# Attention by batch instead of by head pair, with layer norms and gate logits of other batches between its steps, and the norm's root as a power on GpSimd

### Which function is being tuned?

```python
def _layernorm(x, axis=-1, eps=1e-05):
    m = jnp.mean(x, axis=axis, keepdims=True)
    v = jnp.var(x, axis=axis, keepdims=True)
    return (x - m) / jnp.sqrt(v + eps)
...
# layer 0, cross attention: 16 heads of 64 (layer 1: 4 heads of 64, bias bo)
scores = jnp.einsum('bhqd,bhkd->bhqk', q, k) * SCALE
attn = jax.nn.softmax(scores, axis=-1)
out = jnp.einsum('bhqk,bhkd->bhqd', attn, v)
return out @ w_out + b_out
...
# layer 0, mixture of experts on single tokens: the gate's logits, then top 2 of 8
logits = jnp.einsum('bsd,de->bse', input, Wg)
probs = jax.nn.softmax(logits, axis=-1)
top_vals, top_idx = jax.lax.top_k(probs, TOP_K)
```

### What was edited?

The two attentions go batch by batch, with all pairs of a batch one after another, and the loop over pairs is written out. All weights of an attention are loaded ahead of it and stay in SBUF; the token experts' first weights are loaded beside the first eight units. Norms of batches 0 to 2 of a stage run between the attention steps of later batches, as does the norm of batch 3 of the stage before; the gate's logits of batches 0 to 2 are computed there too. In hyena the projections out and the transposes of norms 0 and 1 stand between the inverse transforms. The square root and the reciprocal of a norm, an operation on ScalarE and one on VectorE, become an addition and a power of -0.5 on GpSimd.

```diff
+        at_w = c(8, 6, P)
         at_wout = c(8, D)
-        at_w = c(6, P)
...
-        def over_pairs(eng, pairs, steps):
-
-            steps(0, range(32), True, False)
-            with eng.Fori(1, pairs) as i:
-                steps(i, range(32), False, False)
-            steps(pairs, range(TAIL), False, True)
+        def last_add(pairs, b):
+
+            return 8 * (pairs * (b + 1) + 2)
...
+        def norms_due(n, pairs):
+
+            return {0: (n - 1, 3)} | {last_add(pairs, b): (n, b) for b in range(B - 1)}
...
@@ attention_sync: the weights, once for all pairs
+                sp.dma_start(at_w[:, w0 + cuts[j]:w0 + cuts[j + 1]], I[f"at{n}_w"][:, cuts[j]:cuts[j + 1]]).then_inc(s("w"), 16)
...
+                if n == 1 and u < E8:
+                    sp.dma_start(mo_w1[:, u], I["mo_w1"][:, u]).then_inc(S["mo", "w"], 16)
...
@@ attention_gpsimd
+                if st - 5 in due:
+                    stage, b = due[st - 5]
+                    norm_root(gp, 4 * b, NT * stage + 4 * b, 4 * stage + b)
...
-        def norm_apply(v, t0, r0):
-            v.wait_ge(s("sqrt"), r0 + 1)
-            v.reciprocal(ln_rstd[:, t0:t0 + 4], ln_std[:, t0:t0 + 4]).then_inc(s("rstd"), 1)
-            v.wait_ge(s("rstd"), r0 + 1)
+        def norm_root(gp, t0, c0, r0):
...
+            gp.wait_ge(s("aggr"), c0 + 4)
+            gp.tensor_tensor(ln_var[:, t0:t0 + 4], ln_mv[:, t0:t0 + 4, 1], eps_col[:, :], ALU.add).then_inc(s("rstd"), 1)
+            gp.wait_ge(s("rstd"), 2 * r0 + 1)
+            gp.tensor_tensor(ln_rstd[:, t0:t0 + 4], ln_var[:, t0:t0 + 4], half_col[:, :], ALU.pow).then_inc(s("rstd"), 1)
...
+        def norm_apply(v, t0, r0, tiles=range(4)):
+            v.wait_ge(s("rstd"), 2 * r0 + 2)
...
@@ hyena_tensor, in the loop over the last inverse transforms
-            for g in range(4):
-                pe.wait_ge(s("gated2"), 2 * g + 2)
-                project_out(pe, g, hy_gate2, hy_wout, s("outmm"), s("added"))
-                if g >= 1:
-                    norm_tensor(pe, 0, g - 1)
-            norm_tensor(pe, 0, 3)
+                            b = 2 * half + b2
+                            if b >= 1:
+                                pe.wait_ge(s("gated2"), 2 * b)
+                                project_out(pe, b - 1, hy_gate2, hy_wout, s("outmm"), s("added"))
+                            if b >= 2:
+                                norm_tensor(pe, 0, b - 2)
+            pe.wait_ge(s("gated2"), 8)
+            project_out(pe, 3, hy_gate2, hy_wout, s("outmm"), s("added"))
...
@@ attention_tensor
+                b, pair = u // pairs, u % pairs
...
-            for what in "kqv":
-                project(what, 0, 0, range(PARTS[what]))
-            pe.wait_ge(s("wout"), 16)
-            over_pairs(pe, pairs, steps)
+            project("k", 0, range(2))
+            project("v", 0, range(8))
+            norm_tensor(pe, n - 1, 2)
+            project("q", 0, range(2))
+            pe.wait_ge(s("w"), o("w") + (48 if n == 1 else 32))
+            for st in range(8 * U + TAIL):
...
+                for lead in (9, 13):
+                    if st - lead in due:
+                        stage, b = due[st - lead]
+                        hold(pe, s("add"), 2 * (st // 8 - 2) + (1 if lead == 13 else 0), o("add"))
+                        turn_pair(pe, stage, 4 * b + (2 if lead == 13 else 0), 6)
+                if n == 1 and due.get(st - 17, (0, 0))[0] == 1:
+                    b = due[st - 17][1]
+                    hold(pe, s("add"), 2 * (st // 8 - 2), o("add"))
+                    if b == 0:
+                        pe.wait_ge(S["mo", "w"], 9 * 16)
+                    gate(pe, b, 6)
...
@@ attention_scalar
+                for lead in (10, 14):
+                    if st - lead in due:
+                        stage, b = due[st - lead]
+                        feat_pair(a, stage, 4 * b + (2 if lead == 14 else 0), 6)
...
@@ attention_vector
+                if 4 <= st < 10:
+                    if st == 4:
+                        v.wait_ge(l("turn"), NT * (n - 1) + 12)
+                    add_bias(st - 4)
...
+                for j in range(4):
+                    if st - j in due:
+                        stage, b = due[st - j]
+                        t, c0 = 4 * b + j, NT * stage + 4 * b
+                        if stage == n:
+                            v.wait_ge(s("add"), o("add") + 2 * (pairs * b + pairs - 1) + 1 + j // 2)
+                        v.bn_stats(ln_stat[:, t, :], x_tok[:, t, :]).then_inc(l("stat"), 1)
+                        v.wait_ge(l("stat"), c0 + j + 1)
+                        v.bn_aggr(ln_mv[:, t, :], ln_stat[:, t, :]).then_inc(l("aggr"), 1)
+                for j in range(2):
+                    if st - 6 - j in due:
+                        stage, b = due[st - 6 - j]
+                        norm_apply(v, 4 * b, 4 * stage + b, (2 * j, 2 * j + 1))
+                if n == 1 and due.get(st - 18, (0, 0))[0] == 1:
+                    keep_logits(v, due[st - 18][1], 6)
...
@@ tokens_tensor
-            for g in range(NT // 4 + 1):
-                if g < NT // 4:
-                    norm_tensor(pe, 1, g)
...
+            norm_tensor(pe, 1, 3)
+            pe.wait_ge(S["ln", "feat"], NT + 16)
+            gate(pe, 3, 0)
...
@@ flow_tensor
-                if g >= 1:
+                if 1 <= g < 3:
                     norm_tensor(pe, 3, g - 1)
-            norm_tensor(pe, 3, 3)
...
@@ sequence_scalar; its norms' roots too go to GpSimd
-                        if b and m == 0 and ft in (3, 6):
-                            root(b - 1, 5 if ft == 3 else 6)
...
@@ main program, TensorE
-            for g in range(4):
-                norm_tensor(pe, 4, g)
+            norm_tensor(pe, 4, 3)
             sequence_tensor(pe)
```

More of the change, by code:

```diff
@@ L203, in build @@
         mo_posf = c(2, NT)
-        assert c.at <= at_end
+        assert c.at <= 12288
+        c = Carve(late_mem)
+        mo_w2 = c(E8, 4 * D)
+        mo_b2 = c(E8, D)
+        mo_x = c(2, ROW)
+        mo_xt = c(2, D)
+        mo_h = c(2, FF0)
+        mo_ht = c(2, FF0)
+        mo_y = c(2, D)
+        mo_yg = c(2, 8, D)
+        zero_row = Carve(hyena_mem, REGION - ROW)(ROW)
         mo_tei = sb("mo_tei", [P, SLOT_TILES], I32)
@@ L266, in build @@
         sems("hy", "time phi filt filtcopy proj projcopy gate2 gate2copy dft odd prodim dve dvex inv gated1 sd sdsum gated2 outmm added step")
-        sems("ln", "stat aggr sqrt rstd norm turn feat")
+        sems("ln", "stat aggr rstd norm turn feat")
         ln_done = lambda n: NT * (n + 1)
[L270 to L273, removed]
+        sems("at", "w q k v qh kh vh ql kl vl qd kd s max exp rinv pn turn ph pl av oc ot y add biased")
+        sems("mo", "fill w wlate rl logit step exp both rank place scatter x0 x1 dest xturn xt h hb hturn relu y y2 ys0 ys1 g0 g1 mix")
+        sems("fl", "w step q sig k v den recip vec col con alloc clip max smx rsum comp turn kcopy vcopy kv kvm out gated outmm added biased")
         sems("se", "w0 w1 u0 u1 step mean rl exp pick cwmm cwc hi lo h gelu y bias add affine")
-        biased = sem("biased")
         store = sem("store")
@@ L355, in stack @@
                                      at_qn[h * DH:(h + 1) * DH, part, :].bitcast(F32)).then_inc(s("qd"), 16)
[L357 to L399, removed]
@@ new lines, in attention_sync, with attention_gpsimd @@
+                if n == 1 and u == 0:
+                    sp.wait_ge(S["hy", "inv"], 16)
+                    sp.dma_start(mo_wg, I["mo_wg"]).then_inc(S["mo", "w"], 16)
+                if n == 1 and u < E8:
+                    sp.dma_start(mo_w1[:, u], I["mo_w1"][:, u]).then_inc(S["mo", "w"], 16)
+            sp.wait_ge(s("qd"), o("qd") + 64 * 4 * pairs)
+            sp.wait_ge(s("kd"), o("kd") + 64 * 4 * pairs)
+        def attention_gpsimd(gp, n, pairs):
+            s = lambda k: S["at", k]
+            o = lambda k: at_before(n, k)
+            due = norms_due(n, pairs)
+            for st in range(32 * pairs + TAIL):
+                m = st - 2
+                if 0 <= m < 32 * pairs:
+                    gp.wait_ge(s("rinv"), o("rinv") + m + 1)
+                    gp.tensor_tensor(at_p[:, m % 4, :], at_p[:, m % 4, :],
+                                     at_rinv[:, m % 16:m % 16 + 1].broadcast_to([P, L]), ALU.mult).then_inc(s("pn"), 1)
+                if st - 5 in due:
+                    stage, b = due[st - 5]
+                    norm_root(gp, 4 * b, NT * stage + 4 * b, 4 * stage + b)
@@ L431, in norm_tensor, with turn_pair @@
+        def turn_pair(pe, n, t, bank):
+            s = lambda k: S["ln", k]
+            for h in range(2):
+                pe.wait_ge(s("norm"), NT * n + t + h + 1)
+                for k in range(DK):
+                    mm = pe.transpose(psum[:, bank, (2 * h + k) * P:(2 * h + k + 1) * P],
+                                      x_tok[:, t + h, k * P:(k + 1) * P], ident[:, :])
+            mm.then_inc(s("turn"), 2)
         def norm_tensor(pe, n, g):
```

(155 more changed lines are left out.)

379 lines of the change are left out of this document (158 added, 221 removed).

### Where does the old version spend its time?

One profiled execution on the slowest core, in us unless ns is written; L12 is line 12 of the kernel. 1 busy time (PEld: TensorE's weight loads), 2 busy tenths in 40 slices (PEclk: granted clock), 3 DMA queues, 4 the chain that ended last, 5 costly groups with the idle time before them and its releaser, 6 DMA issues.

```text
span 1776.5 us, 23654 instructions
## 1 busy us (share of the span) xinstructions
PE 1504.5 (85%) x6708; PEld 1078.9 (61%) x6709; DVE 1046.4 (59%) x2233; ACT 757.6 (43%) x1518; POOL 494.6 (28%) x458
## 2 busy tenths in 40 slices
PE   7978969999999999999742999549787999399996
PEld 3433746777777777777540666424264777288885
DVE  2577647777777787777720222361845787734432
ACT  1100026677676676676400222123213777344430
POOL 0354304444444444444224222100001445000000
PEclk9989989999999999999855999869897999699998
DMA  9001114343343333343622121310003344132120
GB/s 307 4 1 47 33 42 107 75 99 89 80 93 93 80 92 94 71 101 91 243 86 83 60 65 60 109 71 0 1 9 71 87 93 95 56 146 102 53 84 12
DMA packets 58283, 141.45 MB, mean 80 GB/s; under 512 B 10221, under 2 KB 29037, under 8 KB 54766
## 3 DMA queue, kind: packets, MB, share of 16 engines
q1 hardware_dynamic: 52814, 125.20, 25.6%
q0 software_dynamic: 5408, 15.49, 2.6%
HBM read 57.78 MB, written 16.81 MB: 42 GB/s over the span
## 4 chain that ended last, share of the span: by engine, by line
PE 73%; DVE 14%; ACT 3%; issue 3%; DMA 3%; POOL 2%; SPq 1%; ACTq 0%; DVEq 0%; POOLq 0%
PE psum L798 7%; PE psum L758 7%; PE psum L772 6%; PE psum L1436 6%; PE psum L738 5%; PE psum L1066 4%; PE psum L736 4%; PE psum L1085 4%; PE psum L1424 4%; PE psum L787 4%; PE psum L742 3%; PE psum L1210 2%; PE psum L473 2%; DVE hyena_mem L691 2%; PE psum L503 2%
## 5 line engine op out<-in xcount | busy, mean ns | idle before, releaser
L391 POOL TENSOR_TENSOR shared_mem<-shared_mem 128x512 f32<-128x512 f32 x320 | 332.5, 1040 | 469.5 <-DVE shared_mem L895 469.5
L833 ACT ACTIVATE shared_mem<-psum,at_negmax 128x512 f32<-128x512 f32 x320 | 220.0, 687 | 163.7 <-DVE at_negmax L886 111.6
L886 DVE TENSOR_REDUCE at_negmax<-psum 128x1 f32<-128x512 f32 x320 | 219.1, 685 | 93.0 <-PE psum L758 93.0
L758 PE MATMUL psum<-at_kd,at_qd 128*128 128x512 f32 x640 | 229.6, 440 | 9.8 <-DMA at_qd<-at_qn 8.8
L901 DVE TENSOR_TENSOR at_pl<-psum,at_ph 128x512 fp32r<-128x512 f32 x320 | 215.1, 673 | 4.0 <-ACT at_ph L840 4.0
L840 ACT ACTIVATE at_ph<-psum 128x512 fp32r<-128x512 f32 x320 | 190.1, 595 | 62.9 <-PE psum L798 59.2
L798 PEld LDWEIGHTS psum<-ident,shared_mem 128*128 128x128 f32 x1280 | 157.2, 141 | 96.7 <-issue 85.7
L798 PE MATMUL psum<-ident,shared_mem 128*128 128x128 f32 x1280 | 192.0, 273 | 2.5 <-DVE at_pl L901 2.5
L772 PE MATMUL psum<-at_ph,at_vd 128*128 128x512 f32 x320 | 127.1, 397 | 1.1 <-DVE at_pl L901 1.1
L772 PE MATMUL psum<-at_pl,at_vd 128*128 128x512 f32 x320 | 125.9, 393 | 0.0
L738 PE MATMUL psum<-shared_mem 128*128 128x512 f32 x168 | 92.7, 637 | 30.7 <-DVE at_vd L875 27.3
(11 more groups left out here) (230 smaller groups left out, 2336.5 us busy)
## 6 DMA issues: line engine op xcount, KB each, us to landing
at_kd<-at_kn SPq DMA_DIRECT2D x168, 256.0 KB, 4.2
at_qd<-at_qn SPq DMA_DIRECT2D x168, 128.0 KB, 2.3
tail_mem<-in_se_w SPq DMA_DIRECT2D x8, 1152.0 KB, 7.3
tail_mem<-in_se_w SPq DMA_DIRECT2D x8, 1028.0 KB, 5.0
sorted_x<-hyena_mem SPq DMA_DIRECT2D x1, 5140.0 KB, 25.4
late_mem<-sorted_x SPq DMA_DIRECT2D x40, 128.5 KB, 2.1
shared_mem<-in_at_w POOLq DMA_DIRECT2D x36, 128.0 KB, 2.4
shared_mem<-in_mo_w SPq DMA_DIRECT2D x1, 4096.0 KB, 12.8
```

The source lines that it names most:

```text
L391: gp.tensor_tensor(at_p[:, m % 4, :], at_p[:, m % 4, :], at_rinv[:, m % 16:m % 16 + 1].broadcast_to([P, L]), ALU.mult).then_inc(s("pn"), 1)
L758: mm = pe.matmul(psum[:, m % 2, :], at_qd[:, b % 2, h, qt * P:(qt + 1) * P], at_kd[:, b % 2, h, part, :], start=part == 0, stop=part == 1)
L833: a.activation(at_p[:, m % 4, :], psum[:, m % 2, :], ACT.Exp, bias=at_negmax[:, m % 2:m % 2 + 1], accum_out=at_sum[:, m % 16:m % 16 + 1]). ...
L886: v.tensor_reduce(at_negmax[:, m % 2:m % 2 + 1], psum[:, m % 2, :], AX.X, ALU.max, negate=True).then_inc(s("max"), 1)
```

### How fast was the old version?

| what | value |
|---|---|
| median of three runs | 1779.17 us (1778.61 to 1779.55) |
| span of the profiled execution | 1776.5 us |
| PE busy | 1504.5 us, 85% of the span |
| DVE busy | 1046.4 us, 59% |
| ACT busy | 757.6 us, 43% |
| POOL busy | 494.6 us, 28% |
| chain of waits, share on PE / DVE / ACT | 73% / 14% / 3% |
| granted PE clock, 320 to 860 us (first attention) | 1.00 until 840 us |
| granted PE clock, 880 to 910 us (norm, gate, start of top 2) | 0.50 |
| last projection out of flow ends, first score of the second attention starts | 1341.8, 1365.7 us |
| last addition of the second attention ends, the router of the sequence experts starts | 1523.4, 1540.7 us |

### Did it help?

Change in run time: -0.61%.

| | before | after |
|---|---|---|
| median | 1779.36 us (4 runs, 1778.61 to 1779.86) | 1767.91 us (4 runs, 1765.17 to 1769.38) |
| ratio | | 0.9939, 95% interval 0.9925 to 0.9953 |
| span of the profiled execution | 1776.5 us | 1767.6 us |

The account below looks back on a forecast made before the run. TensorE was taken to bound both attentions, with norms leaving it waiting between stages. From 1779 us, 48 us saved between stages and 18 us added inside the attentions gave 1749 us, 8 times in 10 between 1733 and 1770 us.

Parts of the forecast that it names:

- The stretches between stages: Between the stages norms leave TensorE waiting; the change was to save 48 us there in all.
- the way to the first score: Hyena to the first attention's first score: reached at about 244 instead of 258 us, 14 us less.
- norm and logits after the first attention: Last product to top 2's first step: only batch 3 left, about 10 instead of 28 us, 18 us less.
- the two ends of the second attention: Before and after the second attention, read as 24 and 17 us: some 8 us saved at each.
- TensorE bounds the attentions: In both attentions TensorE was taken as the limit, so work added to their loops costs time.
- its wait for the values' low part: First attention: TensorE waits about 0.9 us in each unit for this, and hardly otherwise.
- the price of work inside the attentions: Transposes and logits put into loops that TensorE bounds: 18 us lost.
- Eight batches of transposes: TensorE's transposes of normed batches inside the loops: 1.65 us a batch, 13 us lost.
- Three batches of logits: Gate logits inside the loops: half of 3.3 us a batch at full clock, 5 us lost.
- The named way to a slower kernel: Written-out steps or VectorE work delay maxima: 0.25 us in 320 steps, 80 us, about 1829 us; slower at all: 0.07.
- the allowance upwards: Range leaning upwards, to 1770 us, because a small part of the delay of the maxima was thought likely.
- The power: In the norms, the power on GpSimd was taken as no slower than root and reciprocal; no cost counted.

### Why the gain was a third of the forecast

The kernel went from 1779.4 to 1767.9 us, 11.4 us faster; forecast were 30 us, 1749 us with a range of 1733 to 1770. The main cause of the outcome is that the change saves 44 us between the stages and gives 36 us back in the two attentions, into whose steps it puts the work. A unit below is one head pair of one batch, eight steps of an attention; a plain unit carries nothing of the norms or logits.

- The stretches between stages were read rightly. For the way to the first score 14 us were forecast and 13.1 measured; for norm and logits after the first attention 18 us and 15.8; for the two ends of the second attention 16 us and 15.3 (7.4 and 7.9). Together 48 forecast, 44.1 measured. The table read before the change put the first score of the second attention at 1365.7 us, where it started at 1363.4 us; so that end had 21.7 us to save from and not 24.
- That TensorE bounds the attentions held, and so did its wait for the values' low part in nearly every unit (24.2 us in 27 waits from 320 to 860 us before, 18.9 us in 25 from 260 to 860 us after). The written-out steps were not slower: a plain unit takes 18.87 us, against 18.9 to 19.0 us in the hardware loop.
- The step that failed is the price of work inside the attentions: 18 us forecast, 36.4 measured (22.4 in the first, 14.0 in the second). The forecast counted instructions of TensorE and no order between engines. Its own terms were off in both directions. Eight batches of transposes were put at 13 us, from a row of 1.65 us that ran at a granted clock of 0.79; at 1.00, with all four tiles of a batch normed ahead, eight transposes take 0.87 us. Without transposes and copies the unit that carries them falls to the plain 18.87 us, and of its 3.46 us only 0.88 us a batch, 7 us in all, are TensorE's own. Three batches of logits were put at 5 us; with the logits moved behind the attention alone the units lose 8.6 us and the kernel 7.1 us, since each batch takes 1.85 us of products and TensorE then waits 0.86 us until VectorE has copied them out.
- The largest missing term is a wait in TensorE's own order. Transposes, logits and the product with the output weights share one PSUM bank. ScalarE copied the transposes out only after its exponential, which waits for a maximum, and TensorE stood 0.8 to 1.3 us before the next output product, twice a batch in six of the eight batches: twelve waits, 12.7 us in all. With that 0.6 us copy moved to the head of ScalarE's step, and nothing else, two such waits and 1.7 us were left, and the kernel took 1756.5 us, 11.4 us less than the changed one (10.4 us, if the kernel before is taken as measured beside each). The Trainium skill, "TensorE: Matmul & The Clock Gate", section "Step-by-step: what each phase is for", says that only weight loads are pulled ahead and that "the MATMULs themselves stay in program order". The trace agrees: the projection written behind the blocked product starts at 468.20 us, behind its 467.27 us.
- The named way to a slower kernel was VectorE's new work delaying the maxima, in every step. It exists, but mostly at an attention's start: there the bias additions, 1.08 us each, and batch 3's norm meet the first maxima. Without VectorE's and GpSimd's part of the norms the first two units fall from 42.5 to 37.3 us and the kernel by 9.0 us; with six bias additions later, those units take 37.1 us. Some 2 us of both falls are not theirs: in the changed kernel TensorE waits 2.2 us there for the DMA that duplicates the queries, and in another kernel with the same start it doesn't, whose first two units take 40.8 us. In the middle of an attention the statistics cost about 0.5 us a batch. In the second attention the first three units lasted 58.3 us against 52.9 before; without the norms' part 56.1 us, and the bias additions there were not tried. That the time still lies in the range is owed to the allowance upwards, which was made for this term and not for the larger one, the wait for the shared bank.
- The power was taken as no slower than root and reciprocal. It is slower where it is exposed, 1.02 us for 128 x 4 elements, and 1.4 us against 0.6 us with the addition and the gaps. It pays on ScalarE: among the Gelus each root had a table load of 1.28 us ahead of it and one behind, for which TensorE waited 3.0 us in all. The products became 3.6 us shorter, the end behind them 3.05 us longer. With the roots of those norms put back on ScalarE the kernel took 1766.4 us, which can't be told from 1767.9. Of the 3.05 us, 1.65 are the two roots. The other 1.4 us are the end of the program: GpSimd's DRAIN lasts 7.0 us, it now starts with the last power at 1760.3 us, and the span ends right behind it at 1767.6 us, although the wait for the store was over at 1765.8 us. With the roots on ScalarE the same DRAIN ran 243 us before the end, and the stretch was 3.1 us shorter.
- The terms nearly close in the first attention. Three batches of transposes (3.46 us each), three of logits (2.9), the first two units (7.5) and three batches of statistics (0.5) are 28 us; against that a plain unit is some 0.13 us shorter than before, near 4 us over thirty units; that leaves 24 us for the 22.4 measured. Of the 14.0 us of the second attention, 5.5 are its first three units and 3.9 the one unit there that carries transposes among later ones; the other 4.6 us, of which batch 2's norm behind the last scores is a part, were not separated.

### What carries over to other kernels?

Work that fills an idle stretch can be priced by its instructions, but work put into a loop that an in-order engine bounds must be priced by the unit that carries it, with every buffer that it shares: ask who empties the bank, what that engine waits for first, and which instruction of the bounding engine stands next in line. Put the instruction that frees a shared buffer ahead of those that wait for something else; here that was worth as much as the whole change. Small VectorE additions were cheap in the middle of the pipeline (0.6 us for six of them) and dear at its start, where they meet its first steps (4 to 6 us). And look at what an engine does last: work moved onto GpSimd at the very end brought 1.4 us of its DRAIN with it.

### What did the runs show of the hardware?

- The power on GpSimd took 1.02 us for 128 x 4 elements, where the addition of the same shape took 0.21 us.
- A switch of ScalarE's function among the Gelus cost 1.28 us, and the root began 0.02 us after the load had ended. The Trainium skill, "ScalarE: Activation LUTs", section "What ACT_TABLE_LOAD costs", gives about 1.28 us for the load and a drain of 1.38 us beside it; the load agrees with the trace, and no such drain shows in it, so the measurement decides for 1.28 us here.
- TensorE's attention steps written out one by one, in place of a hardware loop of 32 steps a turn, were not slower: 18.87 us a unit written out, 18.9 to 19.0 in the loop.
- GpSimd's DRAIN at the end of the program took 7.01 us where a 128 x 4 power was the last operation, and 10.2 us in the kernel before, where it started at 1508.9 us. There it costs nothing; in the changed kernel, where it starts 7.2 us before the end, it sets the end of the span.
- Eight 128 x 128 transposes in float32 took 0.87 us at a granted clock of 1.00, and 16 products with 8 columns 1.85 us.
